# Routed experts on the tokens that chose them: rows sorted by expert through HBM, in place of dense experts with a weight per token

## The chip, the cores and the metric

The kernel runs on one core of a Trainium2 chip. Its time is the device time of one execution in microseconds (us); where several runs are given, their median counts. Five engines work side by side, each through its own queue of instructions: TensorE (PE in the profile; PEld is its loading of weights, which overlaps the matmuls), VectorE (DVE), ScalarE (ACT), GpSimd (POOL) and SyncE (SP), which here only issues transfers. They wait for each other through semaphores.

## The reference

One layer of a decoder: cross-attention, then a feed-forward block with one shared expert and eight routed ones, of which each token chooses two. All is float32.

```python
# x: 32 x 56 tokens of 128, ctx: 32 x 1500 x 128; 16 heads of 64
x = x + xattn(layernorm(x), ctx)
h = layernorm(x).reshape(1792, 128)
ffn = lambda g, u, d: silu(h @ g.T) * (h @ u.T) @ d.T      # hidden size 352
probs = softmax(h @ gate_w.T)                              # 8 experts
topw, topi = top_k(probs, 2)
topw = topw / (topw.sum(-1) + 1e-20)
comb = zeros(1792, 8); comb[token, topi] = topw
x = x + ffn(shared) + sum(ffn(expert[e]) * comb[:, e] for e in range(8))
```

The reference runs each expert on all tokens and weighs its result with comb, which is zero for six of the eight.

## The kernel before

Attention (lines 137 to 645) comes first and leaves its result with the residual, x1T, in SBUF, turned: 128 features in the partitions, 1792 tokens in the columns. The function ffn (from line 648) does the rest.

Every float32 matmul that matters is made of three fast ones: an operand is rounded to the type float32r (hi) and what is left over is kept beside it (lo); hi x hi, hi x lo and lo x hi are added up in PSUM. So each operand costs a rounding (mostly on ACT) and a subtraction (on DVE or POOL).

The weights of the nine experts are treated as one matrix of 9 x 352 = 3168 hidden rows, cut into 25 units of 128 rows (UNITS). SP loads them in nine pieces of three units (gu_raw, d_raw, three buffers of each); ACT rounds a piece (weights_hi, line 910) and POOL takes the rest (weights_lo, line 798, with its instructions on lines 802 and 805). TensorE turns x1T to tokens, DVE normalises it, TensorE turns it back (turn_back, line 837), ACT and DVE split it in x2_hi and x2_lo, TensorE makes the logits, and a chain of small DVE operations (from line 1028) finds the two largest probabilities and comb. comb goes through HBM (expert_weights), so that SP can load a row of it broadcast over partitions (load_weights, line 772, into five buffers).

The tokens go in four blocks of 448 (BLK, NBLK); the first is written out, the others are a loop (turns), whose addresses stand in registers. In a block the units follow each other: gate_up (line 864) makes gate and up, three matmuls of 448 columns each; ACT makes silu of the gate; POOL multiplies it by the expert weights of the unit (weigh, line 817; the shared expert leaves this out); DVE multiplies with up (hid, line 1089); ACT rounds and DVE subtracts (h_hi, h_lo, lines 965 and 1095); four units later (LAG) down (line 878) adds three matmuls to the block's sum in the PSUM bank acc. Behind the 25 units DVE adds the sum to x1T, and SP stores the block, turned (outT; store, line 767). On TensorE the comb is turned behind the fifth unit of the first block (lines 901 and 903).

Of the kernel before, what the change touches and what calls it, by code (L numbers as in the profile page):

```python
# [24 lines left out]
F32R = mybir.dt.float32r  # L25
ALU = mybir.AluOpType
# [27 lines left out]
HIDS = NE * HID  # L54
UNITS = -(-HIDS // P)
CP = 3
PIECES = -(-UNITS // CP)
BLK = 448
NBLK = TOK // BLK
TPB = BLK // PT  # L60
LAG = 4
RAW = 3
AHEAD = 5
HB = 5


BUF3 = [v % 3 for v in range(UNITS - 1)] + [1]
BUF4 = [v % 4 if v < 16 else (v - 16) % 3 for v in range(UNITS)]


def back(buf, v):

    return next(d for d in range(1, UNITS) if buf[(v - d) % UNITS] == buf[v])


def rows_of(v):
    return min(P, HIDS - v * P)


def parts(v):  # L80

    lo, hi = v * P, v * P + rows_of(v)
    return [(e, slice(max(lo, e * HID) - lo, min(hi, (e + 1) * HID) - lo)) for e in range(lo // HID, (hi - 1) // HID + 1)]


def first_unit(e):
    return e * HID // P


def weight_tiles():  # L90


    tiles = []
    for v in range(first_unit(1), UNITS):
        routed = [(e, r) for e, r in parts(v) if e > 0]
        if len(routed) == 1:
            routed = [(routed[0][0], slice(0, P))]
        if tiles and tiles[-1][2] == routed:
            tiles[-1][1] = v
        else:  # L100
            tiles.append([v, v, routed])
    return tiles


WT = weight_tiles()
WB = 5


def w_loads(b, i):

    return sum(len(experts) for j, (_, _, experts) in enumerate(WT) if j % WB == b and j <= i)

# [7 lines left out]
def build_kernel(nc, x_tok, xT, ctx, ctxT, wq, wk, wv, woT, bo, gate_wT, guT, dT, outT):  # L120
    with ExitStack() as life:
        def sb(stack, name, shape, dt=F32):
            return stack.enter_context(nc.sbuf_tensor(name, shape, dt))

        def ps(stack, name, shape):
            return stack.enter_context(nc.psum_tensor(name, shape, F32))

        def sem(name):
            return life.enter_context(nc.semaphore(name))

        ident = sb(life, "ident", [P, P])
        x1T = sb(life, "x1T", [P, TOK])
        attention(nc, sb, ps, sem, x_tok, xT, ctx, ctxT, wq, wk, wv, woT, bo, ident, x1T)
        ffn(nc, sb, ps, sem, gate_wT, guT, dT, outT, ident, x1T)
# [513 lines left out]
def ffn(nc, sb, ps, sem, gate_wT, guT, dT, outT, ident, x1T):  # L648

    with ExitStack() as st:
        xn2 = sb(st, "xn2", [PT, TT, D])
        x2_hi = sb(st, "x2_hi", [P, TOK], F32R)  # L660
        x2_lo = sb(st, "x2_lo", [P, TOK], F32R)
        gu_raw = [sb(st, f"gu_raw{i}", [P, 2, CP * P]) for i in range(RAW)]
        gu_hi = sb(st, "gu_hi", [P, 2, HIDS], F32R)
        gu_lo = sb(st, "gu_lo", [P, 2, HIDS], F32R)
        d_raw = [sb(st, f"d_raw{i}", [P, CP, D]) for i in range(RAW)]
        d_hi = sb(st, "d_hi", [P, UNITS, D], F32R)
        d_lo = sb(st, "d_lo", [P, UNITS, D], F32R)
# [3 lines left out]
        stats = sb(st, "stats2", [PT, TT, 6])  # L671
        mv = sb(st, "mv2", [PT, TT, 2])
        std = sb(st, "std2", [PT, TT])
        rstd = sb(st, "rstd2", [PT, TT])
        eps = sb(st, "eps2", [PT, 1])

        logitT = sb(st, "logitT", [E, TOK])
        prefer = sb(st, "prefer", [PT, E])
        one_per = {n: sb(st, "r_" + n, [PT, TT]) for n in ("max", "sum", "rec", "top", "place", "total", "norm")}
        per_e = {n: sb(st, "r_" + n, [PT, TT, E]) for n in ("shift", "exp", "prob", "best", "sel1", "rest", "sel2", "sel", "kept")}  # L680
        comb = sb(st, "comb", [PT, TT, E])
        combT = sb(st, "combT", [TT * E, PT])
        silu = [sb(st, f"silu{i}", [P, BLK]) for i in range(4)]
        silw = [sb(st, f"silw{i}", [P, BLK]) for i in range(4)]
        hid = [sb(st, f"hid{i}", [P, BLK]) for i in range(4)]
        h_hi = [sb(st, f"h_hi{i}", [P, BLK], F32R) for i in range(HB)]
        h_lo = [sb(st, f"h_lo{i}", [P, BLK], F32R) for i in range(HB)]
        weight = [sb(st, f"weight{i}", [P, BLK]) for i in range(WB)]
        w_dram = nc.dram_tensor("expert_weights", (E, TOK), F32, kind="Internal").ap()

        gate = [ps(st, f"gate{i}", [P, 512]) for i in range(3)]
        up = [ps(st, f"up{i}", [P, 512]) for i in range(4)]
        acc = ps(st, "acc", [P, 512])
        comb_bank = gate[BUF3[LAG + 1]]
        x_banks = gate + up[0:1]
        l_banks = [up[1][:], up[2][:], up[3][:], acc[:]]
# [3 lines left out]
        eps2_ready, prefer_ready = sem("eps2_ready"), sem("prefer_ready")  # L700
# [3 lines left out]
        rstd2_ready, xn2_ready, xn2_turned = sem("rstd2_ready"), sem("xn2_ready"), sem("xn2_turned")  # L704
        x2_rounded, x2_split = sem("x2_rounded"), sem("x2_split")
        logit_made, logit_copied, logit_turned = sem("logit_made"), sem("logit_copied"), sem("logit_turned")
        chain, shift_ready, exp2_ready, comb_ready = sem("chain"), sem("shift_ready"), sem("exp2_ready"), sem("comb_ready")
        comb_turned, comb_copied, comb_stored = sem("comb_turned"), sem("comb_copied"), sem("comb_stored")
        w_turned, w_first = sem("w_turned"), sem("w_first")
        w_loaded = [sem(f"w_loaded{i}") for i in range(WB)]  # L710
        gate_done, up_done, silu_done, silw_done = sem("gate_done"), sem("up_done"), sem("silu_done"), sem("silw_done")
        hid_done, hhi_done, hlo_done, down_done = sem("hid_done"), sem("hhi_done"), sem("hlo_done"), sem("down_done")
        res_done, stored = sem("res_done"), sem("stored")

        ROUTED = UNITS - first_unit(1)

        def weighed(k, v):

            return ROUTED * k + v - first_unit(1) + 1

        def piece(w):

            v = slice(w * CP, min(w * CP + CP, UNITS))
            return slice(w * CP * P, min((w + 1) * CP * P, HIDS)), v, slice(0, rows_of(v.start))

        def turns(eng, step, tail):

            for v in range(UNITS):
                step(0, v)
            with eng.Fori(1, NBLK) as k:  # L730
                for v in range(UNITS):
                    step(k, v)
            for v in range(tail):
                step(NBLK, v)

        def first(k):
            return isinstance(k, int) and k == 0

        def beyond(k):
            return isinstance(k, int) and k >= NBLK  # L740

        def behind(k, v, lag):

            z = v - lag
            return not (first(k) and z < 0) and not (beyond(k) and z >= 0), UNITS * k + z, z % UNITS

        block = st.enter_context(nc.Block())

        @block.sync
        def _(sp):  # L750
            sp.dma_start(gw_raw[:], gate_wT).then_inc(gw_loaded, 16)
            for w in range(PIECES):
                f, v, r = piece(w)
                n, chunks = f.stop - f.start, v.stop - v.start
                if w >= RAW:
                    sp.wait_ge(gu_split, w - RAW + 1)
                sp.dma_start(gu_raw[w % RAW][:, :, 0:n], guT[:, :, f]).then_inc(gu_loaded[w % RAW], 16)
                if w >= RAW:
                    sp.wait_ge(d_split, w - RAW + 1)
                sp.dma_start(d_raw[w % RAW][r, 0:chunks, :], dT[f].rearrange("(c f) o -> f c o", c=chunks)).then_inc(d_loaded[w % RAW], 16)  # L760


            sp.wait_ge(comb_copied, 1)
            sp.dma_start(w_dram.rearrange("e (t q) -> t e q", q=PT), combT[:]).then_inc(comb_stored, 16)
            sp.wait_ge(comb_stored, 16)

            def store(k):
                sp.wait_ge(res_done, k + 1)
                r = slice(k * BLK, k * BLK + BLK) if isinstance(k, int) else bass.ds(k * BLK, BLK)
                sp.dma_start(outT[:, r], x1T[:, r]).then_inc(stored, 16)  # L770

            def load_weights(k):
                for i, (v, _, experts) in enumerate(WT):
                    if i >= WB:
                        sp.wait_ge(silw_done, weighed(k, WT[i - WB][1]))
                    else:
                        before = max(j for j in range(len(WT)) if j % WB == i)
                        need(sp, silw_done, weighed(k, WT[before][1]) - ROUTED)
# [3 lines left out]
                    if i == WB and not first(k):  # L782
                        store(k - 1)

            load_weights(0)
            with sp.Fori(1, NBLK) as k:
                load_weights(k)
            store(NBLK - 1)
# [347 lines left out]
```

## Time and profile before

| | us |
|---|---|
| median of three runs | 1591.83 (1589.93 to 1592.98) |
| the profiled execution, from its first to its last instruction (span) | 1586.6 |
| of it: attention, up to | 1366.0 |
| feed-forward block | 220.6 |

The profile is of one execution. It gives for each instruction its engine, its line in the kernel, what it writes and reads, its start and its length; views of it add these up. Busy time of TensorE is modelled from the starts: a matmul row is longer than the distance from one to the next, since they are pipelined. The clock that the throttle granted to TensorE is given as a share of the full one.

### The profile page before, as it was taken

The numbers are of one execution on the slowest core, as the hardware profiler recorded it, in microseconds if no ns is written. First come the engines' busy times: TensorE is split into PE (matmuls) and PEld (weight loads), VectorE is DVE, ScalarE is ACT, GpSimd is POOL, SyncE is SP. The second block draws the span as 40 slices with busy tenths as digits, with TensorE's granted clock in tenths as the row PEclk, the third lists the DMA queues.
The fourth block names the chain that finished last, engine by engine and source line by source line (L and its number), as shares of the span: only waits on it lengthen the run. The fifth ranks groups of instructions, "written<-read, shape, count | busy, mean of one in ns | idle before, by whom it ended". The sixth has DMA issues, their size and how long they took to land. (4 is left out here: it accounts for less than half of the span.)

```text
span 1586.6 us, 30516 instructions
## 1 busy us (share of the span) xinstructions
PE 1556.5 (98%) x9077; PEld 1397.7 (88%) x9077; DVE 1195.8 (75%) x2408; ACT 993.8 (63%) x2363; POOL 986.7 (62%) x992
## 2 busy tenths in 40 slices
PE   8999999999999999999999999999999999789999
PEld 6889898989998999989898989898989989679998
DVE  5786868677777777677767686868777787589999
ACT  4666666666665666665666666666666666455555
POOL 4675766666666666665756575766666574465555
PEclk9999999999999999999999999999999999889999
DMA  5110011111111111011111100011111110432321
GB/s 147 40 46 33 34 37 39 39 39 39 39 39 39 39 39 39 19 39 39 39 39 39 38 32 32 34 38 39 39 39 39 39 40 1 117 75 69 69 59 57
DMA packets 29457, 71.05 MB, mean 45 GB/s; under 512 B 3056, under 2 KB 21200, under 8 KB 29424
## 3 DMA queue, kind: packets, MB, share of 16 engines
q1 hardware_dynamic: 29424, 70.64, 14.2%
q8 instruction: 17, 0.28, 0.1%
q14 instruction: 16, 0.13, 0.0%
HBM read 69.65 MB, written 0.97 MB: 45 GB/s over the span
## 5 line engine op out<-in xcount | busy, mean ns | idle before, releaser
L339 POOL TENSOR_SCALAR probs<-probs,small 128x500 f32<-128x500 f32 x672 | 448.0, 683 | 456.6 <-DVE small L620 444.3
L530 ACT ACTIVATE probs<-S,small 128x500 f32<-128x500 f32 x672 | 450.0, 674 | 424.9 <-DVE small L633 424.9
L608 DVE TENSOR_TENSOR pT_lo<-turned,pT_hi 125x512 fp32r<-125x512 f32 x672 | 441.5, 685 | 222.6 <-ACT pT_hi L544 222.5
L631 DVE TENSOR_REDUCE small<-S 128x1 f32<-128x500 f32 x672 | 449.8, 678 | 100.3 <-PE S L359 100.2
L544 ACT ACTIVATE pT_hi<-turned 125x512 fp32r<-125x512 f32 x672 | 376.7, 601 | 44.9 <-PE turned L395 42.6
L395 PEld LDWEIGHTS turned<-ident,probs 128*125 128x125 f32 x2688 | 327.4, 187 | 13.1 <-issue 1.4
L395 PE MATMUL turned<-ident,probs 128*125 128x128 f32 x2688 | 331.5, 272 | 1.2 <-DVE pT_lo L608 1.2
L378 PE MATMUL Ups<-pT_hi,ctx_hi 125*128 125x512 f32 (+1 forms) x768 | 282.2, 367 | 0.9 <-issue 0.8
L357 PE MATMUL S<-ctxT_hi,A_hi 128*128 128x500 f32 x672 | 279.5, 416 | 1.7 <-POOL A_lo L274 1.7
L380 PE MATMUL Ups<-pT_hi,ctx_lo 125*128 125x512 f32 (+1 forms) x768 | 279.6, 364 | 0.0
L379 PE MATMUL Ups<-pT_lo,ctx_hi 125*128 125x512 f32 (+1 forms) x768 | 279.4, 364 | 0.0
L358 PE MATMUL S<-ctxT_lo,A_hi 128*128 128x500 f32 x672 | 260.7, 388 | 0.0
L359 PE MATMUL S<-ctxT_hi,A_lo 128*128 128x500 f32 x672 | 260.6, 388 | 0.0
L378 PEld LDWEIGHTS Ups<-pT_hi,ctx_hi 125*128 125x128 f32 x768 | 144.1, 188 | 26.2 <-issue 7.9
L379 PEld LDWEIGHTS Ups<-pT_lo,ctx_hi 125*128 125x128 f32 x768 | 144.7, 188 | 18.9
L380 PEld LDWEIGHTS Ups<-pT_hi,ctx_lo 125*128 125x128 f32 x768 | 144.1, 188 | 16.6
L827 POOL TENSOR_TENSOR silw<-silu,weight 128x448 f32<-128x448 f32 (+1 forms) x92 | 107.1, 1165 | 75.4 <-ACT silu L954 69.1
L359 PEld LDWEIGHTS S<-ctxT_hi,A_lo 128*128 128x128 f32 x672 | 126.1, 188 | 25.3
L357 PEld LDWEIGHTS S<-ctxT_hi,A_hi 128*128 128x128 f32 x672 | 126.8, 189 | 19.9 <-issue 1.9
L358 PEld LDWEIGHTS S<-ctxT_lo,A_hi 128*128 128x128 f32 x672 | 127.1, 189 | 16.9
L530 ACT ACTIVATION_READ_ACCUMULATOR probs<-S,small 128x1 f32 x672 | 133.0, 198 | 0.0
L1095 DVE TENSOR_TENSOR h_lo<-hid,h_hi 128x448 fp32r<-128x448 f32 (+1 forms) x100 | 119.6, 1196 | 0.2
(152 smaller groups left out, 1683.2 us busy)
## 6 DMA issues: line engine op xcount, KB each, us to landing
raw<-ctxT SPq DMA_DIRECT2D x32, 750.0 KB
raw<-ctx SPq DMA_DIRECT2D x32, 750.0 KB
weight<-expert_weights SPq DMA_DIRECT2D x31, 224.0 KB, 3.3
gu_raw<-guT SPq DMA_DIRECT2D x8, 384.0 KB, 3.7
weight<-expert_weights SPq DMA_DIRECT2D x12, 168.0 KB, 3.2
weight<-expert_weights SPq DMA_DIRECT2D x16, 112.0 KB, 2.8
d_raw<-dT SPq DMA_DIRECT2D x8, 192.0 KB, 3.5
x1T<-xT SPq DMA_DIRECT2D x1, 896.0 KB, 8.1
```

What stands on the lines that cost most here:

```text
L339: nc.gpsimd.tensor_scalar(pr[:, c], pr[:, c], rec_sum[:, n % 2:n % 2 + 1], 1.0, ALU.mult, ALU.mult).then_inc(norm_done, 1)
L357: nc.tensor.matmul(out, A_hi[u][:, r], ctxT_hi[u][:, c], start=True, stop=False)
L358: nc.tensor.matmul(out, A_hi[u][:, r], ctxT_lo[u][:, c], start=False, stop=False)
L359: nc.tensor.matmul(out, A_lo[u][:, r], ctxT_hi[u][:, c], start=False, stop=True).then_inc(s_ready, 1)
L378: nc.tensor.matmul(out, ctx_hi[u][:, c, :], pT_hi[half][:, c, :], start=(c == 0), stop=False)
L379: nc.tensor.matmul(out, ctx_hi[u][:, c, :], pT_lo[half][:, c, :], start=False, stop=False)
L380: mm = nc.tensor.matmul(out, ctx_lo[u][:, c, :], pT_hi[half][:, c, :], start=False, stop=(c == KC - 1))
L395: mm = nc.tensor.transpose(turned[q][0:KP, j, :], probs[(n - 1) % 2][:, c:c + KP], ident[:])
L530: nc.scalar.activation(probs[n % 2][:, t * THIRD:t * THIRD + THIRD], S[:, t, 0:THIRD], ACT.Exp, bias=neg_max[:, n % 2:n % 2 + 1], accum_ou ...
L544: nc.scalar.activation(pT_hi[half][:, q * CQ:q * CQ + CQ, place * P:place * P + P], turned[q][0:KP, :, :], ACT.Copy).then_inc(hi_done, 1)
L608: nc.vector.tensor_tensor(pT_lo[half][:, c, r], turned[q][0:KP, :, :], pT_hi[half][:, c, r].bitcast(F32), ALU.subtract).then_inc(lo_done, 1)
L631: nc.vector.tensor_reduce(part_max[:, t:t + 1], S[:, t, 0:THIRD], AX.X, ALU.max).then_inc(pmax_done, 1)
```

## The change

Attention stays. In ffn the shared expert stays dense, but the tokens now lie in the rows of a tile: 14 tiles of 128 tokens (TQ). The routed experts are run on rows sorted by expert. 2 x 1792 rows, with each expert's part filled up to whole tiles, need at most 35 tiles (SL). So there are 49 items (NI).

- POOL clears a tile for the sorted rows and SP writes it to HBM (x_by_slot, 35 x 128 rows of 132 words, 2.37 MB). Each row has the normalised token, a number that says where its result goes (IDCOL) and its weight (WCOL). xw holds two copies of all tokens in this form.
- The router keeps its chain on DVE, then finds for each token and choice a slot: TensorE counts by matmuls with a triangular matrix and ones (ranks) how many tokens before it chose the same expert, DVE adds the first slot of the expert, and it works out the number of the expert of each of the 35 tiles.
- POOL sends the rows to their slots by 28 indirect transfers of 128 rows. SP loads them back in nine groups of up to four tiles.
- The items run in three steps, one item apart: gate and up; the hidden tile turned by three transposes; down. A routed item reads its weights by a register, which TensorE loads from the list of experts (expert_of). Its result is scaled by the weight in the rows and sent by POOL, by one indirect transfer for each tile, to the place of its token and choice (y_by_choice).
- At the end SP reads both results of every token back, DVE adds them to the shared expert's result with the residual, and SP stores the tokens as rows (out).

Expert e's weights are now one piece of 704 columns for gate and up, and three chunks of 128 hidden rows for down, hi and lo side by side (d_both). The diff, cut:

```diff
+TQ = TOK // P
+NC3 = -(-HID // P)
+SL = (2 * TOK + E * (P - 1)) // P
+ROW = 132
+IDCOL, WCOL = 128, 129
+NI = TQ + SL
+XG = 4
+XB = 4
+YB = 4
+GROUPS = [range(g, min(g + 4, TQ)) for g in range(0, TQ, 4)]
...
+        gate = [ps(st, f"gate{i}", [P, 512]) for i in range(2)]
+        up = [ps(st, f"up{i}", [P, 512]) for i in range(2)]
+        turned_h = [ps(st, f"turned_h{i}", [P, 512]) for i in range(2)]
         acc = ps(st, "acc", [P, 512])
+        turned_x = ps(st, "turned_x", [P, 512])
...
         @block.sync
+            for e in range(RAW):
+                load_weights(e)
+            sp.wait_ge(init_ready, 2)
+            sp.dma_start(xs_dram.rearrange("(j p) c -> p j c", p=P), xinit).then_inc(xs_cleared, 16)
+            for e in range(RAW, NE):
+                load_weights(e)
+            sp.wait_ge(xs_sent, 16 * 2 * TQ)
+            for g in range(-(-SL // XG)):
...
+                sp.dma_start(xs_sb[g % XB][:, 0:n, :], xs_dram[first * P:(last + 1) * P, :].rearrange("(j p) c -> p j c", p=P)
+                             ).then_inc(xs_loaded[g % XB], 16)
+            for r in range(SL - YB, SL):
+                sp.wait_ge(y_sent[r % YB], sent(r))
...
         @block.gpsimd
+            nc.gpsimd.memset(xinit, 0.0).then_inc(init_ready, 1)
...
+            for e in range(3):
+                weights_lo(e)
+            for n in range(len(GROUPS)):
+                copy_xn(n)
+            for e in range(3, NE):
+                weights_lo(e)
+            pool.wait_ge(xs_cleared, 16)
...
+            pool.wait_ge(slots_ready, 4)
+            for t in range(TQ):
+                for k in range(2):
+                    pool.indirect_dma_start(out=xs_dram, out_offset=bass.IndirectOffsetOnAxis(ap=slot_at[k][:, t:t + 1], axis=0),
+                                            in_=xw[k][:, t, :], in_offset=None).then_inc(xs_sent, 16)
+            for r in range(SL):
+                pool.wait_ge(y_done, TQ + r + 1)
+                pool.indirect_dma_start(out=y_dram, out_offset=bass.IndirectOffsetOnAxis(
+                    ap=xs_rows(r)[:, IDCOL:IDCOL + 1].bitcast(U32), axis=0),
+                    in_=y_sb[r % YB][:], in_offset=None).then_inc(y_sent[r % YB], 16)
...
         @block.tensor
+            def gate_up(i, expert):
...
+                    nc.tensor.matmul(o, sh, wh, start=True, stop=False)
+                    nc.tensor.matmul(o, sh, wl, start=False, stop=False)
+                    nc.tensor.matmul(o, sl, wh, start=False, stop=True).then_inc(done, 1)
...
+            def down(i, expert):
...
+                for c in range(NC3):
...
+                    nc.tensor.matmul(acc[:, 0:2 * D], h_hi[i % 2][:, c, :], both, start=(c == 0), stop=False)
+                    mm = nc.tensor.matmul(acc[:, 0:D], h_lo[i % 2][:, c, :], high, start=False,
+                                          stop=(c == NC3 - 1 and r is not None))
+                if r is None:
+                    mm = nc.tensor.matmul(acc[:, 0:D], x1T[:, i * P:i * P + P], ident[:], start=False, stop=True)
...
+            def expert_of(r):
+                return pe.value_load(expert_at[0:1, r:r + 1], min_val=1, max_val=E)
+            for i in range(NI + 2):
+                if i == TQ:
+                    turn_h(i - 1)
+                    down(i - 2, None)
+                    pe.wait_ge(slots_ready, 4)
+                    turn_x(0)
+                    turn_x(1)
+                    pe.wait_ge(experts_ready, 1)
+                    expert[0] = expert_of(0)
+                if i < NI:
+                    gate_up(i, expert.get(item(i)))
+                if TQ <= i < NI - 1:
+                    expert[item(i) + 1] = expert_of(item(i) + 1)
+                if i == 1:
+                    ranks()
+                if i != TQ:
+                    if 0 < i <= NI:
+                        turn_h(i - 1)
+                    if i > 1:
+                        down(i - 2, expert.get(item(i - 2)))
+                if TQ <= i < NI - 2:
+                    turn_x(item(i) + 2)
...
         @block.scalar
             act.wait_ge(shift_ready, 1)
             nc.scalar.activation(per_e["exp"][:], per_e["shift"][:], ACT.Exp).then_inc(exp2_ready, 1)
+            for e in range(3, NE):
+                weights_hi(e)
...
         @block.vector
+                nc.vector.scalar_tensor_tensor(out=y_sb[r % YB][:], in0=acc[:, 0:D], scalar=xs_rows(r)[:, WCOL:WCOL + 1],
+                                               in1=y_part[r % 2][:], op0=ALU.mult, op1=ALU.add).then_inc(y_done, 1)
...
+            for g, tiles in enumerate(GROUPS):
+                t = slice(tiles[0], tiles[-1] + 1)
+                dve.wait_ge(y_loaded[g], 32)
...
+                nc.vector.tensor_tensor(acc_tok[:, t, :], acc_tok[:, t, :], y_back[:, 0, t, :], ALU.add).then_inc(added, 1)
```

## Rows read from the trace of the kernel before

**Rows 1.** The page: span, and busy time, share and instructions of each engine.

```profile
span 1586.6 us, 30516 instructions
PE 1556.5 (98%) x9077; PEld 1397.7 (88%) x9077; DVE 1195.8 (75%) x2408; ACT 993.8 (63%) x2363; POOL 986.7 (62%) x992
```

**Rows 2.** Stretches: start:end, length, busy of PE PEld DVE ACT POOL, clock, DMA, GB/s.

```profile
1366.00:1383.60 17.60, 10.15 (x60) 6.34 (x60) 12.67 (x58) 12.02 (x23) 11.64 (x18) 0.80 0.76 214
1383.60:1397.80 14.20, 9.00 (x37) 7.62 (x36) 11.33 (x26) 9.29 (x17) 8.33 (x6) 0.74 0.29 83
1397.80:1411.00 13.20, 10.77 (x30) 8.95 (x31) 8.62 (x11) 5.20 (x12) 10.94 (x10) 0.64 0.54 105
1411.00:1580.00 169.00, 169.00 (x833) 154.99 (x831) 158.26 (x191) 98.92 (x185) 99.91 (x87) 1.00 0.26 66
1580.00:1586.60 6.60, 2.83 (x11) 1.45 (x9) 3.10 (x5) 0.68 (x2) 0.30 (x1) 0.86 0.09 35
```

**Rows 3.** Order of time, TensorE: start us, length us, engine, line, operation, operands.

```profile
1324.49 1.47 PE L395 MATMUL turned<-ident,probs 128*125 128x128 f32 x12
...
1358.15 0.34 PE L378 MATMUL Ups<-pT_hi,ctx_hi 125*128 125x384 f32 x1
...
1359.19 0.34 PE L378 MATMUL Ups<-pT_hi,ctx_hi 125*128 125x384 f32 x1
...
1361.59 3.80 PE L419 MATMUL misc<-U,Fw 128*128 128x112 f32 x32 [0.67 <-ACT U L552]
...
1442.08 0.37 PE L874 MATMUL gate<-x_hi,gu_hi 128*128 x1
...
1442.89 0.37 PE L875 MATMUL up<-x_lo,gu_hi 128*128 x1
```

**Rows 4.** POOL by line: count, duration ns min/median/max, first to last start, forms.

```profile
L271 POOL TENSOR_SCALAR ctxT_hi<-raw x32: 1440/1447/1454, 15.2 to 1271.0; 128x1500 fp32r<-128x1500 f32 x32
L802 POOL TENSOR_TENSOR gu_lo<-gu_raw,gu_hi x9: 590/1827/1967, 1371.1 to 1403.3; 128x768 fp32r<-128x768 f32 x8, 128x192 fp32r<-128x192 f32 x1
L805 POOL TENSOR_TENSOR d_lo<-d_raw,d_hi x9: 453/1017/1388, 1372.9 to 1403.8; 128x384 fp32r<-128x384 f32 x8, 96x128 fp32r<-96x128 f32 x1
```

**Rows 5.** Chain of waits, 1380 to 1412: start us, length us, engine, tile, line.

```profile
1383.69 1.28 ACT L947
...
1386.62 0.30 DVE r_best L1033
...
1389.10 0.99 DVE r_best L1033
```

**Rows 6.** Order of time, SP's queue, 1365 to 1400: the issue of a transfer.

```profile
1368.98 0.55 SPq L757 DMA_DIRECT2D gu_raw<-guT  x1
```

**Rows 7.** The page, DMA issues: out<-in, operation, count, KB each, us to landing.

```profile
outT<-x1T SPq DMA_DIRECT2D x4, 224.0 KB, 3.2
expert_weights<-combT SPq DMA_DIRECT2D x1, 56.0 KB, 2.1
gw_raw<-gate_wT SPq DMA_DIRECT2D x1, 4.0 KB, 1.6
```

**Rows 8.** Order of time, TensorE, 1388 to 1436: a wait, and matmuls behind it.

```profile
1395.45 0.45 PE L901 MATMUL gate<-ident,comb 112*128 112x112 f32 x1 [4.04 <-DVE comb L1062]
...
1399.12 0.57 PE L874 MATMUL gate<-x_hi,gu_hi 128*128 128x448 f32 x1
1399.49 0.57 PE L875 MATMUL gate<-x_lo,gu_hi 128*128 128x448 f32 x1
```

**Rows 9.** Order of time, DVE: two operations of 112 and 448 columns.

```profile
1365.42 0.33 DVE L642 SCALAR_TENSOR_TENSOR x1T<-misc,small,x1T 128x112 f32<-128x112 f32 x1 [11.09 <-PE misc L419]
...
1411.58 0.61 DVE L1089 TENSOR_TENSOR hid<-up,silw 128x448 f32<-128x448 f32 x1
```

**Rows 10.** ACT, the writers of d_hi: count, duration ns min/median/max, starts, forms.

```profile
L917 ACT ACTIVATE d_hi<-d_raw x9: 300/508/522, 1370.9 to 1398.4; 128x384 fp32r<-128x384 f32 x8, 96x128 fp32r<-96x128 f32 x1
```

More of the change, by code:

```diff
@@ L53 @@
 NE = E + 1
[L54 to L61, printed above, removed]
-RAW = 3
[L63 to L111, printed above, removed]
+TQ = TOK // P
[4 more added lines that the diff above has]
+NI = TQ + SL
+RAW = 3
+XG = 4
+XB = 4
+YB = 4
+GROUPS = [range(g, min(g + 4, TQ)) for g in range(0, TQ, 4)]
 def need(eng, sem, value):
@@ L681, in ffn @@
[L681 to L689, printed above, removed]
@@ L691, in ffn @@
-        gate = [ps(st, f"gate{i}", [P, 512]) for i in range(3)]
-        up = [ps(st, f"up{i}", [P, 512]) for i in range(4)]
+        stats = sb(st, "stats2", [P, TQ, 6])
+        mv = sb(st, "mv2", [P, TQ, 2])
+        std = sb(st, "std2", [P, TQ])
+        rstd = sb(st, "rstd2", [P, TQ])
+        eps = sb(st, "eps2", [P, 1])
+        logitT = sb(st, "logitT", [E, TOK])
+        prefer = sb(st, "prefer", [P, E])
+        one_per = {n: sb(st, "r_" + n, [P, TQ]) for n in ("max", "sum", "rec", "top1", "top2", "place", "total", "norm", "slot0", "slot1")}
@@ new lines, in ffn @@
+        per_e = {n: sb(st, "r_" + n, [P, TQ, E]) for n in ("shift", "exp", "prob", "best", "sel1", "rest", "sel2", "at", "pick")}
+        sel = sb(st, "sel", [P, TQ + 1, E], F32R)
+        slot_at = [sb(st, f"slot_at{k}", [P, TQ], U32) for k in range(2)]
+        tri, ones = sb(st, "tri", [P, P]), sb(st, "ones", [P, P])
+        before_r, ones_r = sb(st, "before_r", [P, P], F32R), sb(st, "ones_r", [P, P], F32R)
+        steps_of = sb(st, "steps_of", [P, E, TQ])
+        above = sb(st, "above", [P, E, TQ])
@@ new lines, in ffn @@
+        y_back = shared_rows[:, 0:2 * TQ * D].rearrange("p (k t d) -> p k t d", k=2, d=D)
+        xs_sb = [sb(st, f"xs{i}", [P, XG, ROW]) for i in range(XB)]
+        xh = [sb(st, f"xh{i}", [P, P], F32R) for i in range(2)]
+        xl = [sb(st, f"xl{i}", [P, P], F32R) for i in range(2)]
+        silu = [sb(st, f"silu{i}", [P, HID]) for i in range(2)]
+        hid = [sb(st, f"hid{i}", [P, NC3 * P]) for i in range(2)]
+        h_hi = [sb(st, f"h_hi{i}", [P, NC3, P], F32R) for i in range(2)]
+        h_lo = [sb(st, f"h_lo{i}", [P, NC3, P], F32R) for i in range(2)]
@@ L715, in ffn @@
[L715 to L745, printed above, removed]
-        block = st.enter_context(nc.Block())
+        chain, shift_ready, exp2_ready, sel_ready = sem("chain"), sem("shift_ready"), sem("exp2_ready"), sem("sel_ready")
+        rank_ready, slots_ready, experts_ready = sem("rank_ready"), sem("slots_ready"), sem("experts_ready")
@@ L763, in _ @@
[L763 to L778, printed above, removed]
-                    for e, r in experts if i > 0 or not first(k) else []:
-                        sp.dma_start(weight[i % WB][r, :], w_dram[e - 1:e, bass.ds(k * BLK, BLK)].broadcast_to([r.stop - r.start, BLK])
-                                     ).then_inc(w_loaded[i % WB], 16)
-                    if i == WB and not first(k):
-                        store(k - 1)
@@ L859, in _ @@
[L859 to L861 removed]
+            logits(len(GROUPS) - 1)
+            pe.wait_ge(logit_copied, len(GROUPS))
+            for t in range(TQ):
+                mm = nc.tensor.transpose(l_banks[2][:, t * E:t * E + E], logitT[:, t * P:t * P + P], ident[0:E, 0:E])
             mm.then_inc(logit_turned, 1)
[L864 to L876 removed]
@@ L878, in down @@
-            def down(k, v):
-                exists, n, z = behind(k, v, LAG)
-                if not exists:
-                    return
-                rows = rows_of(z)
-                if z == 0:
-                    need(pe, res_done, k)
-                    if first(k):
-                        pe.wait_ge(w_first, 1)
-                if first(k) and z % CP == 0:
-                    pe.wait_ge(d_split, z // CP + 1)
-                pe.wait_ge(hlo_done, n + 1)
-                out, hh, hl = acc[:, 0:BLK], h_hi[z % HB][0:rows, :], h_lo[z % HB][0:rows, :]
-                nc.tensor.matmul(out, d_hi[0:rows, z, :], hh, start=(z == 0), stop=False)
-                nc.tensor.matmul(out, d_hi[0:rows, z, :], hl, start=False, stop=False)
-                nc.tensor.matmul(out, d_lo[0:rows, z, :], hh, start=False, stop=(z == UNITS - 1)).then_inc(down_done, 1)
@@ L895, in step @@
-            def step(k, v):
-                if not beyond(k):
-                    gate_up(k, v)
-                if first(k) and v == LAG:
-                    pe.wait_ge(comb_ready, 1)
-                    pe.wait_ge(silu_done, LAG + 2 - back(BUF3, LAG + 1))
-                    nc.tensor.transpose(comb_bank[:, 0:PT], comb[:].rearrange("p t e -> p (t e)"), ident[0:PT, 0:PT]).then_inc(comb_turned, 1)
-                    for j in range(TPB):
-                        mm = nc.tensor.transpose(acc[:, j * PT:j * PT + PT], comb[:, j, 0:1].broadcast_to([PT, P]), ident[0:PT, 0:PT])
-                    mm.then_inc(w_turned, 1)
-                down(k, v)
@@ new lines, in _ @@
+            link(nc.vector.tensor_tensor(p["prob"][:], p["exp"][:], each("rec"), ALU.mult))
+            dve.wait_ge(prefer_ready, E)
+            select("prob", "top1", "sel1")
+            link(nc.vector.scalar_tensor_tensor(out=p["rest"][:], in0=p["sel1"][:], scalar=-2.0, in1=p["prob"][:],
+                                                op0=ALU.mult, op1=ALU.add))
+            select("rest", "top2", "sel2")
+            nc.vector.tensor_tensor(sel[:, 0:TQ, :], p["sel1"][:], p["sel2"][:], ALU.add).then_inc(sel_ready, 1)
```

507 lines of the change are left out of this document (297 added, 210 removed).

## The prediction

> **What bounds the kernel now.** I read four views: the page for the whole, the table by stretches for the stages, the list in order of time for the pitch of single instructions, and the chain of waits for what ends last between the stages. Over the whole span TensorE is busy for 98% [rows 1]. The stretches [rows 2] show where the change lies: the feed-forward block runs from 1366.0 to 1586.6, 220.6 us, and the attention ahead of it is not touched. In the block, 17.6 us go to normalisation and logits, 27.4 us to the router and a slow start (TensorE busy for 9.0 of 14.2 us, then at a mean granted clock of 0.64), 169.0 us to a stretch in which TensorE is busy all the time at clock 1.00, and 6.6 us to the end. In the long stretch 833 matmul rows make 169.0/833 = 0.203 us each, which is also the distance from one to the next, 0.81 for four of 448 columns [rows 3]. So the dense experts are bound by TensorE's instruction count, and only in that stretch is a matmul saved worth its time.
>
> **What is removed.** 25 units in 4 blocks with 9 matmuls each are 900 matmuls of 448 columns, 900 x 0.203 = 183 us. With them go the multiplication by expert weights on POOL and the loads of those weights, which end last only at the start.
>
> **What takes its place on TensorE.** 49 items (14 dense tiles of the shared expert, 35 tiles of sorted rows). An item has 6 gate/up matmuls of 352 columns: 384 columns are 1.04/6 = 0.173 apart and 448 are 0.203 [rows 3], so 352 are 0.159, and 6 are 0.95 us. Three transposes of the hidden tile at 1.47/12 = 0.123 [rows 3] are 0.37. Down has three matmuls of 256 columns and three of 128. By columns they would be 0.115 and 0.058; but small matmuls that each bring new weights stand 3.80/32 = 0.119 apart [rows 3], so I take 0.115 and 0.11: 0.68 us. One transpose of the next rows is 0.12. A routed item is 2.12 us of TensorE, 35 are 74; a shared one is 2.3 (it adds the residual by a float32 matmul in two passes, 0.24, in place of the transpose), 14 are 32. Altogether 106 us in place of 183: TensorE loses 77 us of work. What the change is worth is this less the new serial steps.
>
> **Up to the first scatter.** The scatters stand behind all of POOL's weight splitting. POOL first clears 4620 words a partition; at 1447/1500 ns a word [rows 4] that is 4.5 us, and some twenty small operations add 3: 1373.5. A piece of weights is 1.83 x 704/768 + 1.02 = 2.7 us [rows 4]; three of them 8.1, with about 1 us of waits for ACT, then the copies of 1792 words, 2.3 us: 1385. Six more are 16.2, with 2 us of waits: 1403. That is close to where the nine pieces end now, 1403.8 + 0.45 (the last rows of POOL's share have x9 up to 1403.8) [rows 4]. SP's weight loads now queue behind the clearing of the sorted buffer, 2.37 MB: at 214 GB/s [rows 2] 11 us from 1370.5, so the fourth piece lands about 1384.5, just in time. The router on DVE has 31 dependent steps. One is about 0.3 us, or 1.0 us while POOL splits weights [rows 5]; 31 x 0.33, the exponential 1.9 with its table load of 1.3, and four slowed steps 2.8 are 15 us from 1382.5: the slots are ready at 1397.5, before POOL. So the router's length is hidden behind POOL by 5 us; if POOL were earlier, the router would be next.
>
> **The scatters.** 28 indirect transfers of 128 rows, one after the other on POOL's queue. The trace has none. The lower bound is SP's issue of a transfer, 0.55 us [rows 6]; the upper is that each ends only when it has landed, as the 56 KB write to HBM does in 2.1 us [rows 7]. I take 1.2, near the geometric middle (1.1) and a little up, since POOL writes 128 addresses itself: 33.6 us, to 1436.6 (15.4 to 58.8 us). Beside it the Trainium skill (DMA: Bandwidth & Descriptors, Anatomy of one DMA) fits about 2.0 us plus bytes/436,000 to a transfer issued by GpSimd, and puts most of the 2 us down to the receipt of the write; taken as a serial price it would be 2.15 us each, 27 us more in the sum for 28. No row shows which part of it POOL must wait for.
>
> What covers the scatters: the 14 shared items. They can't start with the router; ACT does six pieces of weights first, the last of which lands about 1398, so silu starts about 1400 and the shared items end about 1400 + 32 + 6 = 1438 (drain and a slow clock in it). The cover is nearly whole: 5 us of TensorE idle remain. Cheaper scatters therefore give at most 4 us, dearer ones cost all of their price.
>
> **From the scatters to the first routed item.** Last landing 2.1, load of the first four tiles 3.2 (as the 224 KB store; [rows 7]), turn and two roundings 1.3: 1443.2. The idle costs the clock: after the 4.0 us wait that ended at 1395.4 the matmuls stood 0.37 apart in place of 0.203 [rows 8]. For some 5 us at the lower level I add 2.0: 1445.2.
>
> **The routed loop** decides most. DVE has hid, h_lo, y and the rest of x: about 0.51 + 0.55 + 0.33 + 0.30 = 1.7 us, from 0.61 for 448 columns and 0.33 for 112 [rows 9]. ACT has four at 0.30 (128 columns) to 0.51 (384) [rows 10], 1.6 us. Both fit beside 2.12. But TensorE's queue now also loads the expert's number into a register between gate/up and the transposes, and works out about seven addresses from it. No row shows a register load. From below it is nothing: now too the matmuls of the loop over blocks read from addresses held in registers, and the pitch stays 0.203 [rows 3]. From above it is a small transfer's round trip, 1.6 us [rows 7], wholly open. I take 0.75, nearer to the issue of a transfer (0.55) [rows 6], since the data is in SBUF and some matmuls still run when the load starts. Thus 2.87, say 2.9 us an item. The Trainium skill (DMA: Bandwidth & Descriptors, Latency and other measured facts) gives a floor of about 600 ns for such a load; with that alone exposed an item would be 2.72, 6 us less in all. 34 steps of 2.9 are 98.6: 1543.8.
>
> **The end.** The last item's chain (gate/up, silu and product, turn, two roundings, down, two scalings) is 5.3 us, its scatter and landing 1.2 + 2.1, reading 1.84 MB back at 214 GB/s 8.6 + 1.6 us, the last sum 0.8, the last store 3.2: 1566.5. Now the end after the long stretch is 6.6 us [rows 2]; it becomes 23.
>
> **Sum.** 1566.5 of span against 1586.6. The span is that of one profiled execution; the median of the timed runs, 1591.83, is 5.2 above it. So 1566.5 + 5.2 = **1572 us**, 1.3% less. Of the 77 us saved, 20 arrive.
>
> **Rivals.**
> A. The register work is hidden as addresses are now. The item is then 2.15: 34 x 0.75 = 25.5 less, 1546. For it: the pitch of 0.203 with addresses in registers. Against it: those are worked out once in a block, the new ones anew in each item.
> B. TensorE's own queue is the bound: the load is open in full (1.6 us) and the item 3.7. 34 x 0.83 = 28 more: 1600, slower. It decides from an item of 3.4 us on, where 17 us of gain are used up. It needs no fault, only a register load that waits as long as a small transfer.
> C. POOL waits for each indirect transfer to land, 2.1 us. 29 x 0.9 = 26 more: 1598, slower; it decides from 1.8 us on.
> D. The clock. With gaps of 0.75 us in each 2.9, the grant may fall to 1.2 GHz in the routed loop. The work is then 2.12 x 0.37/0.203 = 3.9 and the item 4.6: 1630. For it: it was 0.74 and 0.64 in the two stretches with pauses [rows 2]. Against it: those pauses were of 2 to 4 us.
> E. The change saves work but the new serial steps take its place entirely (the items don't start beside the scatters, since POOL's weights come later than I have them). It gives about 1590 if POOL is 15 us later, no change.
>
> **How the numbers follow.** Forecast with its own spread of some 12 us 0.46, A 0.16, B 0.14, C 0.12, D 0.07, E 0.05. From 1544 to 1604 leaves out the lower half of A, D, and the tails of B and C, less than 2 in 10. A difference of 0.2% (3.2 us) is about what the runs can tell. Faster: the forecast but for its upper tail, and A, 0.61; same 0.08; slower B, C, D and tails, 0.31.
>
> **What would show it.** In the changed profile: the first indirect transfer at about 1403 behind POOL's last split; 28 of them 1.2 us apart (2.1: C); the first gate matmul with rounded sorted rows at 1443; from one such item to the next 2.9 us (2.15: A, 3.7: B), the open time lying ahead of the transposes of the hidden tile; the granted clock 1.00 in that loop (0.5: D); 23 us from the last routed gate/up to the end. The prediction fails if two of the bounds go the same way, or if a buffer (one bank for down, two for the rest) makes TensorE wait in each item for ACT or DVE, which I hold to fit with 0.4 us to spare.

## The result, and the profile after

| | before | after |
|---|---|---|
| median of all runs, us | 1590.88 (1589.31 to 1592.98) | 1542.25 (1541.62 to 1543.08) |
| ratio to before, 95% interval | | 0.9695 (0.9681 to 0.9708) |
| span of the profiled execution, us | 1586.6 | 1539.9 |

The change is 3.0% faster. The forecast was 1572 with a range from 1544 to 1604: the sign was right, the time lies 1.75 us below the range.

The page of the changed kernel, against [rows 1] and [rows 7]:

```profile
span 1539.9 us, 29996 instructions
...
PE 1479.0 (96%) x8979; PEld 1335.5 (87%) x8979; DVE 1118.5 (73%) x2414; ACT 954.6 (62%) x2330; POOL 951.0 (62%) x981
...
x_by_slot<-shared_rows SPq DMA_DIRECT2D x1, 2310.0 KB, 14.9
```

TensorE's busy time falls by 77.5 us, near the 77 that the prediction took off; 46.7 of them reach the span. Where the rest went is in the table by stretches (columns as in [rows 2]). Attention, which the change leaves alone, ends 1.2 us later in this execution than in the one before, so every border behind it stands that much later:

```profile
1366.00:1384.20 18.20, 11.05 (x61) 6.81 (x59) 15.14 (x56) 10.38 (x20) 15.07 (x31) 0.72 0.99 227
1384.20:1404.40 20.20, 5.53 (x29) 5.18 (x27) 18.74 (x37) 10.01 (x17) 17.56 (x16) 0.61 0.53 163
1404.40:1435.60 31.20, 30.35 (x218) 29.68 (x218) 20.18 (x51) 12.00 (x25) 23.89 (x25) 0.92 0.16 53
1435.60:1446.40 10.80, 0.96 (x3) 0.36 (x2) 0.58 (x2) 0.56 (x2) 3.20 (x4) 0.70 0.46 125
1446.40:1517.70 71.30, 71.26 (x537) 70.46 (x537) 53.32 (x135) 49.61 (x132) 29.67 (x31) 0.97 0.17 47
1517.70:1539.90 22.20, 4.26 (x32) 3.73 (x30) 8.47 (x16) 2.89 (x7) 3.91 (x5) 0.67 0.50 140
```

They are: normalisation and logits; the router, with TensorE nearly idle; the shared items; a wait of TensorE of 10.8 us; the routed loop, in which TensorE is busy for 71.26 of 71.30 us; the end. The chain of waits (start us, length us, what) names what sets each border:

```profile
1375.77 11.41 DMA gu_raw<-guT
1387.20 0.80 ACT gu_hi L943
1388.07 1.67 POOL gu_lo L773
...
1404.37 1.20 POOL x_by_slot L799
...
1438.75 2.26 DMA x_by_slot<-xw,slot_at
1441.03 2.92 DMA xs<-x_by_slot
1444.09 0.46 PE turned_x L909
...
1446.44 0.66 PE gate L871
...
1524.78 2.24 DMA y_by_choice<-y_sb,xs
...
1529.98 5.29 DMA shared_rows<-y_by_choice
```

POOL's weight splitting leads to the first scatter, the 28 scatters to the first routed gate, TensorE's loop to the last result, and the reading back to the end. The scatters by line (count, duration ns min/median/max, first to last start):

```profile
L799 POOL DMA_INDIRECT x_by_slot<-xw,slot_at x28: 955/962/1204, 1404.4 to 1438.8; - x28
...
DMA to landing us min/median/max: 2.3/2.3/3.4
```

From first to last start 34.4 us in 27 steps, 1.27 each: the next one goes while the one before is still on its way. One routed item on TensorE, in order of time (as [rows 3]):

```profile
1455.61 0.40 PE L871 MATMUL gate<-gu_hi,xh 128*128 x1
...
1456.50 0.32 PE L873 MATMUL up<-gu_hi,xl 128*128 x1
1456.66 0.49 PE L881 MATMUL turned_h<-ident,hid 128*128 128x128 f32 x3
1456.90 0.37 PE L898 MATMUL acc<-d_both,h_hi 128*128 x1
...
1457.64 0.28 PE L909 MATMUL turned_x<-ident,xs 128*128 128x128 f32 x1
1457.68 0.41 PE L871 MATMUL gate<-gu_hi,xh 128*128 x1
```

1.05 us for gate and up, 0.24 for three transposes, 0.74 for down, 0.04 for the turn: 2.07 in all, where the prediction had 2.12 of work and 0.75 of waiting. Nothing is open ahead of the transposes, where it had put the wait for the register. The records of TensorE's queue (PEldq) have the load of this item (count, duration ns min/median/max, first to last start):

```profile
L912 PEldq TENSOR_LOAD <-expert_at x1: 301/301/301, 1455.7 to 1455.7; - x1
```

It starts with the first gate matmul. The last record of its line ends at 1456.24, while the matmuls of up are still on the array, and 0.42 us before the transposes start. From the third routed item on this distance is 0.2 to 0.5 us.

### The profile page after: what moved, and what is told of

Read it like the earlier page. It is cut to its first block and busy times, and to the rows that moved or that the text cites. A ratio compares the mean times of both kernels' runs of the same rounds, so it can differ in the third digit from the quotient of the medians.

```text
span 1539.9 us, 29996 instructions
## 1 busy us (share of the span) xinstructions
PE 1479.0 (96%) x8979; PEld 1335.5 (87%) x8979; DVE 1118.5 (73%) x2414; ACT 954.6 (62%) x2330; POOL 951.0 (62%) x981
## 5 line engine op out<-in xcount | busy, mean ns | idle before, releaser
L314 PEld LDWEIGHTS S<-ctxT_hi,A_lo 128*128 128x128 f32 x672 | 126.5, 188 | 25.5
L229 POOL TENSOR_TENSOR ctx_lo<-raw,ctx_hi 125x1536 fp32r<-125x1536 f32 x32 | 111.7, 3492 | 0.0
L229 POOL TENSOR_TENSOR ctxT_lo<-raw,ctxT_hi 128x1500 fp32r<-128x1500 f32 x32 | 109.3, 3415 | 0.1
## 6 DMA issues: line engine op xcount, KB each, us to landing
x_by_slot<-shared_rows SPq DMA_DIRECT2D x1, 2310.0 KB, 14.9
```

The source lines that it names most:

```text
L314: nc.tensor.matmul(out, A_lo[u][:, r], ctxT_hi[u][:, c], start=False, stop=True).then_inc(s_ready, 1)
```

## The experiments

The theory: the load of the expert's number and the addresses run in TensorE's own queue while matmuls that it has already handed over keep the array busy, so they cost nothing; the scatters are the path up to the loop. The rivals: a smaller part of the load is open; the shared items are the bound ahead of the loop. All ratios are to the kernel before; differences in us are to the changed kernel's 1542.25. The kernel before was measured again beside each group of kernels, with medians from 1589.63 to 1590.88, so a difference of some 2 us is about what can be told.

**No register.** One expert's address for all routed tiles.

```diff
-                return pe.value_load(expert_at[0:1, r:r + 1], min_val=1, max_val=E)
+                return 1
```

> Every routed tile uses expert 1 at a fixed address: no register load and no address worked out in TensorE's queue (so the routed part is computed with one expert's weights). Hidden (the load and the addresses run in TensorE's queue while matmuls already handed over still run): the routed item stays at 2.07 us from one to the next and the time at 1542 within 3 us. Partly open: the matmuls alone would take less than 2.07, up to 0.3 us an item less, so up to 10 us less, 1532 to 1539.

Measured 1541.39, ratio 0.9691 (0.9674 to 0.9707). The routed gates run from 1446.8 to 1518.9, 2.12 for each of 34 steps, against 2.10 with the register; from the third step on both kernels take 2.04 to 2.08, and the rest is one longer wait in the second step (4.11 against 3.07). So the load and all the addresses cost nothing that can be measured. That is the step that the prediction missed.

**The load where it is needed.**

```diff
-                    expert[0] = expert_of(0)
+                if TQ <= i < NI:
+                    expert[item(i)] = expert_of(item(i))
                 if i < NI:
                     gate_up(i, expert.get(item(i)))
-                if TQ <= i < NI - 1:
-                    expert[item(i) + 1] = expert_of(item(i) + 1)
```

> The load of an item's expert stands directly ahead of the gate matmuls that need it, not one item earlier behind the gate and up matmuls. Hidden by what is queued ahead: the down matmuls and the turn of the next rows ahead of it (0.75 us of array time) still cover most of load and addresses; item 2.07 to 2.5, the time 1542 to 1557. If a load that is needed at once is open by what my prediction took (0.75 us): item 2.8, 1567; if by a small transfer's round trip (1.6 us): item 3.6, 1595.

Measured 1549.35, 0.9747 (0.9731 to 0.9763): 7.1 us more. The routed gates take 77.4 us in place of 71.3, 0.18 more an item. In order of time on TensorE:

```profile
1480.95 0.29 PE L909 MATMUL turned_x<-ident,xs 128*128 128x128 f32 x1
1481.39 0.42 PE L871 MATMUL gate<-gu_hi,xh 128*128 x1
...
1483.42 0.29 PE L909 MATMUL turned_x<-ident,xs 128*128 128x128 f32 x1
1483.46 0.41 PE L871 MATMUL gate<-gu_hi,xh 128*128 x1
```

Every other item has 0.3 to 0.6 us from the turn to the gate, the others the usual 0.04 (from gate to gate 2.3 to 2.6 and 2.1). Where the load stands decides part of its price: behind six long matmuls nothing, behind the short ones of down 0.18.

**More loads.** Three more of the same number in each item, not used; and, in another kernel, one more.

```diff
+                    for _ in range(3):
+                        expert_of(item(i) + 1)
                     expert[item(i) + 1] = expert_of(item(i) + 1)
```

> Three more loads of the same number in each item, at the same place; the result isn't used. The trace's records of TensorE's queue have 0.30 us for a load and 0.58 from its start to the next instruction. Hidden: there is slack of some 0.3 to 1.0 us behind the gate and up matmuls, so of 3 x 0.58 = 1.74 some 0.7 to 1.4 come out: item 2.8 to 3.5, the time 1566 to 1591. If a load is already open now, each further one costs its full price: item 3.8 and more, 1601 and up. If loads overlap each other: no change, 1542.

Measured 1604.19, 1.0094 (1.0077 to 1.0111): slower than before. In order of time on TensorE:

```profile
1488.83 0.32 PE L873 MATMUL up<-gu_hi,xl 128*128 x1
1490.97 0.52 PE L881 MATMUL turned_h<-ident,hid 128*128 128x128 f32 x3 [1.82 <-issue]
```

> One more load of the same number in each item, its result not used. With three more (e3) the item grew from 2.07 to 3.9 us, 0.61 for each load, and the clock fell in part of it. If loads follow each other in TensorE's queue and the first one just fits beside the gate and up matmuls: one more costs 0.3 to 0.6 an item, 10 to 21 us, 1552 to 1563. If the room is for two and e3's item is long because of the clock alone: 1542 to 1545.

Measured 1559.53, 0.9812 (0.9792 to 0.9832):

```profile
1483.39 0.32 PE L873 MATMUL up<-gu_hi,xl 128*128 x1
1484.02 0.52 PE L881 MATMUL turned_h<-ident,hid 128*128 128x128 f32 x3 [0.31 <-issue]
```

Now the open time stands where the prediction had put it, ahead of the transposes. With two loads all 23 of these waits between 1455 and 1515 are put down to issue, TensorE's own queue. With four the profile names DVE's hid for 18 of 29 of them, but the hid that the transposes read is that of the item before, done 2.5 us or more ahead of them. The queue's records tell which it is; for the item of two loads above:

```profile
L912 PEldq TENSOR_LOAD <-expert_at x2: 299/299/299, 1482.6 to 1483.3; - x2
```

One load starts 0.65 us after the other, and in both kernels the transposes start 0.17 us behind the last record of the last load in most items. The routed gates go from 1445.5 to 1578.6 with four loads, 3.91 an item, and from 1446.2 to 1535.4 with two, 2.62; with one it is 2.10. From two loads to four it is 0.65 for each load, the clock's share in it (below); from one to two it is 0.52. So the loads follow each other in TensorE's queue, 0.65 us each, and beside the first there was room for only some 0.1 us more. In these kernels a load reaches the time only by what is longer than the matmuls handed over ahead of it. The Trainium skill (DMA: Bandwidth & Descriptors, Latency and other measured facts) has about 600 ns as the floor of such a load. The 0.65 us of the records agree with that size. Rival B's point, an item of 3.4 us, lies between these two kernels, as their signs do.

**Half the scatters.**

```diff
-            sp.wait_ge(xs_sent, 16 * 2 * TQ)
+            sp.wait_ge(xs_sent, 16 * TQ)
...
-                    sp.dma_start(y_back[:, k, t, :], y_rows[:, k, t, :]).then_inc(y_loaded[g], 16)
+                    sp.dma_start(y_back[:, k, t, :], y_rows[:, 0, t, :]).then_inc(y_loaded[g], 16)
...
-                for k in range(2):
+                for k in range(1):
                     pool.indirect_dma_start(out=xs_dram, ...
```

> Only the 14 indirect transfers of the first choice are sent to the sorted buffer; the rows of the second choice stay cleared, and the first choice's results are read back twice (so the second choice is left out). The number and the size of all other work stay. Scatters are the path up to the routed loop: they end 14 x 1.265 = 17.7 us earlier, and the end of the shared items (last down at 1435.5) takes over: the first routed gate comes at 1438 in place of 1446.4, the clock has no long pause ahead of it: 8 to 10 us less, 1532 to 1534. As my prediction had the cover: at most 4 us and the clock's 2 less, 1536. If the shared items were the bound all along: 1542.

Measured 1532.85, 0.9646 (0.963 to 0.9662): 9.4 us less. In order of time on TensorE:

```profile
1435.29 0.44 PE L902 MATMUL acc<-ident,x1T 128*128 128x128 f32 x2
1435.57 0.27 PE L909 MATMUL turned_x<-ident,xs 128*128 128x128 f32 x1
...
1437.59 0.42 PE L871 MATMUL gate<-gu_hi,xh 128*128 x1 [0.73 <-DVE xl L1115]
```

The shared items end when they did, the turn follows at once, and the first routed gate comes 8.9 us sooner; the loop, now without a long pause ahead of it, is 70.3 us in place of 71.3. So the scatters were the path, and the shared items, next in line, leave 9 us for cheaper ones, not the 4 of the prediction.

**POOL waits for each scatter.** Rival C, made true.

```diff
                             in_=xw[k][:, t, :], in_offset=None).then_inc(xs_sent, 16)
+                    pool.wait_ge(xs_sent, 16 * (2 * t + k + 1))
```

> GpSimd waits behind each of the 28 indirect transfers to the sorted buffer until it has landed (rival C of the prediction, made true). The last transfer of the changed kernel landed 2.26 us after its start; with the 0.3 us between two transfers that makes 2.6 to 2.8 each in place of 1.265: 37 to 43 us more, 1579 to 1585. If the 2.26 us are mostly the end of a queue that holds several transfers, a single one lands sooner, 1.6 to 2.0 us: 9 to 20 us more, 1551 to 1562.

Measured 1576.9, 0.9919 (0.9903 to 0.9936): 34.7 us more. By line:

```profile
L799 POOL DMA_INDIRECT x_by_slot<-xw,slot_at x28: 954/957/1202, 1405.4 to 1474.5; - x28
...
DMA to landing us min/median/max: 2.3/2.3/2.5
```

69.1/27 = 2.56 each in place of 1.27, and the whole difference reaches the end. So a queue that doesn't wait for landings pays 1.27 for a transfer that lands after 2.3. By the fit in the Trainium skill (DMA: Bandwidth & Descriptors, Anatomy of one DMA) one of these transfers of 66 KB would take 2.15 us, an estimate from its figures. That is near the 2.3 to the landing and not the price on the queue.

**The order of rows in HBM.**

```diff
-            sp.dma_start(xs_dram.rearrange("(j p) c -> p j c", p=P), xinit)...
+            sp.dma_start(xs_dram.rearrange("(p j) c -> p j c", p=P), xinit)...
...
-            y_rows = y_dram[0:2 * TOK, :].rearrange("(k t p) d -> p k t d", k=2, p=P)
+            y_rows = y_dram[0:2 * TOK, :].rearrange("(k p t) d -> p k t d", k=2, p=P)
...
```

The numbers in the rows (IDCOL) are changed to fit.

> Only the order of rows in the two buffers in HBM is changed: the clearing of the sorted buffer and the reading back of the results run over rows that are contiguous for a partition (18 KB and 2 KB in place of 528 and 512 bytes). If the small pieces make the transfers slow: the clearing (14.9 us) ends 5 us sooner, GpSimd's wait of 2.5 us for the fourth piece of weights goes, the first scatter comes 1.4 us sooner (then the slots are last); the reading back at the end is 2 to 4 us shorter: 1536 to 1539. If the bytes alone count: 1542.

Measured 1542.94, 0.9705 (0.9689 to 0.9721): no gain. Yet the clearing became faster, by the page and in order of time on POOL:

```profile
x_by_slot<-shared_rows SPq DMA_DIRECT2D x1, 2310.0 KB, 8.9
```

```profile
1401.83 0.99 POOL L777 TENSOR_TENSOR d_both<-d_raw,d_both 128x384 fp32r<-128x384 f32 x1
1406.59 1.20 POOL L799 DMA_INDIRECT x_by_slot<-xw,slot_at  x1 [3.77 <-DVE slot_at L1108]
```

POOL ends 1.4 us sooner although attention ended 1.2 later, and then waits 3.8 us for the slots. The reading back at the end is only 0.5 us shorter (21.7 us from the last routed gate, against 22.2). What was taken from POOL's wait for weights came back in the router's chain on DVE, which POOL slows. In the changed kernel the chain looks like this (order of time, DVE):

```profile
1387.98 0.27 DVE L1069 TENSOR_REDUCE r_top<-r_rest 128x14 f32<-128x112 f32 x1
1388.28 1.59 DVE L1070 TENSOR_TENSOR r_best<-r_rest,r_top 128x112 f32<-128x112 f32 x1
1389.90 0.95 DVE L1071 TENSOR_TENSOR r_best<-r_best,prefer 128x112 f32<-128x112 f32 x1
1390.89 0.27 DVE L1072 TENSOR_REDUCE r_place<-r_best 128x14 f32<-128x112 f32 x1
...
1401.76 1.22 DVE L1108 CAST slot_at<-r_slot 128x14 uint32<-128x14 f32 x1
```

On POOL, in the same execution:

```profile
1388.07 1.67 POOL L773 TENSOR_TENSOR gu_lo<-gu_raw,gu_hi 128x704 fp32r<-128x704 f32 x1 [2.46 <-ACT gu_hi L943]
1389.70 1.03 POOL L777 TENSOR_TENSOR d_both<-d_raw,d_both 128x384 fp32r<-128x384 f32 x1
```

Nine steps on DVE between 1388 and 1403 take 0.92 to 1.64 us; the reductions between them keep 0.27. Each of the nine ends 0.02 to 0.14 us behind the end of one of POOL's subtractions (the first two at 1389.87 and 1390.85, POOL's at 1389.74 and 1390.73): such a step lasts until the subtraction beside it is over. In the kernel with the other order of rows POOL's splitting has no pause of 2.5 us ahead of it, more of the chain falls beside it, and twelve steps take 0.93 us or more. The Trainium skill (GPSIMD Engine Reference, Specifications) states that POOL shares its way to SBUF with DVE's instructions that have two SBUF inputs or run in a mode of two ports. Which steps are slow agrees with that for the seven with two tensors in SBUF. The other two, the sum with a constant on line 1092 and the cast at 1401.76, have one tensor; whether they run in such a mode no run here shows.

**Less of the splitting on POOL.** Five experts' weights on POOL, the last four on DVE between the shared items, and three more raw buffers.

```diff
-RAW = 3
+RAW = 6
+POOL_E = 5
...
-            for e in range(3, NE):
+            for e in range(3, POOL_E):
                 weights_lo(e)
...
```

> GpSimd splits the weights of five experts ahead of the scatters, VectorE those of the last four in pieces between the shared items (three more raw buffers, so that loads don't wait). If the path to the first scatter is GpSimd's splitting, and the router's chain on VectorE is late only since GpSimd's splitting slows it (0.95 to 1.6 us for steps of 0.27): the slots are ready at 1397 to 1400 in place of 1403, scatters and routed loop come 4 to 7 us sooner, 1535 to 1538. If the chain is as long by itself: the scatters start at 1403, 1541. If VectorE's pieces stretch the shared items beyond the scatters: 1542 and more.

Measured 1540.0, 0.9685 (0.9668 to 0.9701): 2.3 us less, about half of the lower end of what was expected; the interval overlaps that of the changed kernel, so it is at most a small gain. Two more kernels put it together with the order of rows.

```diff
                     turn_x(0)
-                    turn_x(1)
                     pe.wait_ge(experts_ready, 1)
...
+                if i == TQ:
+                    turn_x(1)
```

> Both of the two above, and the turn of the second sorted tile moved behind the gate and up matmuls of the first (1.1 us of chain ahead of the loop). If they add: 3 to 6 from the order of rows, 4 to 7 from GpSimd, 1 from the turn: 8 to 14 us less than the changed kernel, 1528 to 1534. If they share one path (the first scatter): 6 to 9 less, 1533 to 1536.

Measured 1540.53, 0.9688 (0.9672 to 0.9705), 1.7 us less, where 6 to 14 were expected; this interval overlaps too. The first gate came 3.2 us sooner, but the second item now waited for its turn (3.23 us from gate to gate in place of 1.99), and the last gate came at 1516.7, as in the kernel with five experts on POOL (1516.8). So the turn of the second tile was better where it was. The last kernel leaves it there.

```diff
-            pool.wait_ge(slots_ready, 4)
-            for t in range(TQ):
-                for k in range(2):
+            for k in range(2):
+                pool.wait_ge(slots_ready, 3 + k)
+                for t in range(TQ):
...
+                act.dma_start(y_back[:, 1, t, :], y_rows[:, 1, t, :]).then_inc(y_loaded[g], 16)
```

> As v2, but with the turn of the second sorted tile where the changed kernel has it (in v2 the first gate came 3.2 us sooner, the third only 0.9); the 14 transfers of the first choice go as soon as its slots are there, 0.7 us ahead of the second choice's; the second choice's results are read back through ScalarE's queue beside SyncE's. First scatter at 1400.5 to 1401.5 in place of 1404.4, the third item 3 us sooner, the end 0.5 to 2 us shorter: 1537 to 1539. If the slots come late again, since the chain has GpSimd and the rank matmuls in it: 1540.

Measured 1539.84, 0.9683 (0.9665 to 0.97), the fastest of those that do the whole layer, 2.4 us less; its interval overlaps that of the changed kernel, so it is at most a small gain. In order of time, DVE and then POOL:

```profile
1392.96 0.28 DVE L1079 TENSOR_TENSOR r_best<-r_rest,r_top 128x112 f32<-128x112 f32 x1
...
1397.99 0.28 DVE L1109 TENSOR_TENSOR above<-turned_x,steps_of 128x112 f32<-128x112 f32 x1 [2.65 <-PE turned_x L848]
...
1401.43 1.20 POOL L800 DMA_INDIRECT x_by_slot<-xw,slot_at  x1 [8.94 <-DVE slot_at L1117]
```

With POOL silent, the same kind of step takes 0.28, and now the rank matmuls on TensorE, at 2.65 us of waiting, and the chain behind them are the path; POOL waits 8.9 us. So three paths that end within some 3 us of each other lead to the first scatter: with POOL's and DVE's shortened it came 3.0 us sooner (1401.4 against 1404.4). Counted from the first turn of x1T, right behind attention (1368.6 here, 1367.3 in the changed kernel), it is 4.3 us, and the block up to the end takes 168.1 us in place of 172.6. This start moves from 1366.8 to 1369.0 between the profiled executions of the kernels after the change, which is as much as the gains of the last three kernels; the medians hold 2.4 us of the 4.5.

## Why the prediction was wrong, by its steps

| step | forecast | measured |
|---|---|---|
| slots ready | 1397.5 | 1403.0 |
| first scatter | 1403 | 1404.4 |
| one scatter | 1.2 | 1.27 |
| shared items end | 1438 | 1435.6 |
| first routed gate, with the clock's 2.0 | 1445.2 | 1446.4 |
| from one routed item to the next | 2.9 | 2.10 |
| 34 of them | 98.6 | 71.3 |
| from the last routed gate to the end | 22.7 | 22.2 |
| span | 1566.5 | 1539.9 |

The difference of the spans is 26.6 us: 27.3 less in the loop, 0.5 less at the end, 1.2 more ahead, and these 1.2 are attention's later end in the execution after. The step that failed is "I take 0.75, nearer to the issue of a transfer": the register load that the sum put open on TensorE's path lies beside the matmuls, and its part of the path is nothing (2.10 us an item with it, 2.12 without). Of the 29.5 us between the sum, 1571.7, and the median, 1542.25, this term is 25.5. The prediction held the number for it, the pitch of 0.203 with addresses in registers, and named it as rival A with 1546 and a chance of 0.16; it argued against A that the new addresses are worked out anew in each item, and the kernel without any register shows that this costs nothing. Its size was near, 0.65 by the queue's records, its place on the path wrong. What would have told: the six gate and up matmuls ahead of the transposes are 0.95 us by the prediction's own pitch, longer than the load it took, and they can cover it if they are handed over before it starts, as they were.

A second term added 2.8: the median lies 2.4 us above the span, not 5.2 as before, since one profiled execution falls anywhere among the runs. Another 1.9 are the rounding up from 2.87 to 2.9 and the item's work, 2.10 where it took 2.12.

Two steps missed without moving the time. The slots were ready 5.5 us later than forecast: four slowed steps were counted, nine came, but POOL's splitting still ended 1.2 us after them. And the cover was taken too long by 2.4 us, while the path through the scatters came to the first gate 3.2 us later than the 1443.2 that stood there before the clock's 2.0; so the gain of cheaper scatters was put at 4 us and is 9.

Two terms came out near by luck. No row showed an indirect transfer, and 1.2 was taken near the middle of a range from 0.55 to 2.1. And the end's 22.2 us are made of other parts than the forecast's: from the last routed gate to its scatter 7.1 us in place of 5.3, the scatter with its landing 2.2 in place of 3.3, the reading back 8.2 in place of 10.2.

The rivals: A came, at 1542 where it had 1546. B (the load open in full) did not: the item is 2.10 and not 3.7. C (POOL waits for each landing) did not come by itself; made true, it costs more than its price of 0.9 for each, 1.29, and ends at 1577, faster than before, since the loop is as cheap as in A. D (the clock) did not come: the granted clock is 1.00 from 1450 to 1515. It did come in part where the waits were long: with 0.3 to 0.5 us of them in each item (two loads) it stayed at 1.00 between 1455 and 1515, with up to 1.8 (four loads) its mean was 0.88. E did not come.

## What to carry to other kernels

A register load on TensorE has a price in its queue (0.65 us here) and a place: put it directly behind the longest run of matmuls ahead of its use, and compare its price with that run before counting it as open. Where work is sorted through HBM, the indirect transfers are a serial stage of their own (1.27 us for 128 rows); look for what covers them and don't let their queue wait for landings (2.56 in place of 1.27 here). And before a stage is shortened, look at which other engine it slows: POOL's splitting and DVE's router were tied, so the gain of one came back as the loss of the other.

## What the runs showed that was not expected

The room beside one load is only some 0.1 us: a second one already costs 0.52 us an item, 17 us in all. The clearing of 2.37 MB took 14.9 us in pieces of 528 bytes and 8.9 in rows of 18 KB, but it bought nothing. And of DVE's operations of the same size, some took up to six times as long beside POOL's splitting (1.59 against 0.27), the reductions none longer: the slowed ones ended with POOL's subtraction.
